# Pad rows stored for whole expert regions ahead of the router, instead of eight placed blocks behind it, in a convolution, attention and mixture-of-experts kernel

**Trace summary.** One profiled execution on the slowest core, in us unless ns is written; L12 is line 12 of the kernel. 1 busy time (PEld: TensorE's weight loads), 2 busy tenths in 40 slices (PEclk: granted clock), 3 DMA queues, 4 the chain that ended last, 5 costly groups with the idle time before them and its releaser, 6 DMA issues. The chain is left out here.

```text
span 285.0 us, 5013 instructions
## 1 busy us (share of the span) xinstructions
PE 252.9 (89%) x1468; PEld 202.5 (71%) x1469; DVE 201.5 (71%) x501; ACT 143.0 (50%) x252; POOL 96.2 (34%) x100
## 2 busy tenths in 40 slices
PE   7669899998997999998487899999999999999960
PEld 5457756654564789997365688777898888888850
DVE  0375876669689889897890599998666767576740
ACT  0162877665215786545419436744636354454520
POOL 3110353234012110117783032533443525353442
PEclk9988999999999899999759999999999999999985
DMA  7399990000029001104474923333333332434221
GB/s 213 87 347 372 386 370 12 0 0 2 0 79 349 17 0 37 39 1 134 153 198 120 312 38 49 57 44 52 57 44 68 46 58 53 56 57 56 38 32 23
DMA packets 24084, 28.89 MB, mean 101 GB/s; under 512 B 4096, under 2 KB 18944, under 8 KB 23936
## 3 DMA queue, kind: packets, MB, share of 16 engines
q1 hardware_dynamic: 16880, 20.25, 22.2%
q0 software_dynamic: 4368, 6.96, 13.7%
q10 hardware_dynamic: 2816, 1.43, 2.1%
HBM read 21.05 MB, written 7.59 MB: 100 GB/s over the span
## 5 line engine op out<-in xcount | busy, mean ns | idle before, releaser
L495 POOL DMA_INDIRECT out<-tiles,ids x23 | 43.3, 1883 | 76.8 <-DMA out<-tiles,ids 48.8
L1264 ACT ACTIVATE parts<-wo_all 128x1024 fp32r (+1 forms) x23 | 24.4, 1062 | 47.5 <-PE bank L993 47.5
L1743 DVE TENSOR_TENSOR parts<-wo_all,parts 128x1024 fp32r<-128x1024 f32 x23 | 28.2, 1226 | 11.6 <-ACT parts L1264 11.5
L960 PE MATMUL bank<-high,parts 128*128 (+1 forms) x92 | 31.0, 418 | 0.9 <-ACT parts L1270 0.9
L528 PE MATMUL bank<-pad_rows 128*128 128x256 f32 x90 | 26.5, 447 | 2.9 <-POOL pad_rows L423 1.1
L964 PE MATMUL bank<-high,parts 128*128 (+1 forms) x92 | 29.0, 396 | 0.0
L450 POOL TENSOR_TENSOR parts<-wv_all,parts 64x512 fp32r<-64x512 f32 x12 | 15.7, 1312 | 35.6 <-DVE parts L1377 24.0
L1396 DVE TENSOR_TENSOR wo_all<-bank,wo_all 128x512 f32<-128x512 f32 x36 | 23.0, 685 | 6.7 <-PE bank L617 5.3
L443 POOL TENSOR_TENSOR rstd<-var_e,neg_half 128x2 f32<-128x2 f32 (+2 forms) x13 | 9.9, 762 | 45.8 <-DVE var_e L1500 24.0
L528 PEld LDWEIGHTS bank<-pad_rows 128*128 128x128 f32 x90 | 19.6, 225 | 6.6 <-DMA routed<-xrow,slot 1.2
L460 POOL DMA_INDIRECT routed<-xrow,slot x16 | 18.7, 1171 | 12.1 <-DVE slot L1639 7.6
(11 more groups left out here) (196 smaller groups left out, 558.7 us busy)
## 6 DMA issues: line engine op xcount, KB each, us to landing
wg_all<-in_w_gate SPq DMA_DIRECT2D x8, 512.0 KB, 9.8
wv_all<-in_w_value SPq DMA_DIRECT2D x8, 512.0 KB, 11.5
wo_all<-in_w_out SPq DMA_DIRECT2D x8, 512.0 KB, 6.8
tiles<-routed SPq DMA_DIRECT2D x24, 132.5 KB, 2.1
sel_om_sb<-in_sel POOLq DMA_DIRECT2D x1, 1152.0 KB, 7.0
x_sb<-in_x SPq DMA_DIRECT2D x4, 256.0 KB, 5.5
out<-t_tok SPq DMA_DIRECT2D x4, 256.0 KB, 2.4
routed<-pad_rows SPq DMA_DIRECT2D x5, 132.5 KB, 4.6
```

The lines of the kernel that those rows point to most:

```text
L495: pool.indirect_dma_start(out, bass.IndirectOffsetOnAxis(ap=ids[:, slot_:slot_ + 1], axis=0), y_moe[:, slot_, :], None, compute_op=ALU.add ...
L960: pe.matmul(o, xgT[:, slot_, 0, k * P:(k + 1) * P], w_high(k), start=(k == 0), stop=False)
L1264: act.activation(wo_r[:, 0, :], wo_all[:, bass.ds(e * (FT * C), FT * C)], ACT.Copy).then_inc(S["wo_hi"], 1)
L1743: dve.tensor_tensor(wo_r[:, 1, :], wo_all[:, bass.ds(e * (FT * C), FT * C)], wo_r[:, 0, :].bitcast(F32), ALU.subtract).then_inc(S["wo_lo"], 1)
```

**Timings so far.**

| | us |
|---|---|
| median of 3 runs | 284.61 |
| lowest and highest | 283.38, 284.95 |
| the profiled execution's own time | 286.85 |
| its span in the trace | 285.0 |
| TensorE busy | 252.9 (89%) |
| VectorE busy | 201.5 (71%) |
| GpSimd busy | 96.2 (34%) |

**Task.**

```python
logits = xf @ gate_w + expert_bias
probs = softmax(logits)
rw, sel = top_k(probs, 2)
rw = rw / (rw.sum(axis=-1, keepdims=True) + 1e-08)
combine = zeros((N, E)).at[arange(N)[:, None], sel].add(rw)
for wg, wv, wo, we in experts:                      # all 8
    hidden = silu(xf @ wg) * (xf @ wv)
    out = out + we[:, None] * (hidden @ wo)
t = t + out                                         # xf = layernorm(t)
```

**Patch.** The eight stores behind the router are gone, and `pad_row` with them. In their place SyncE stores pad rows over all eight regions, one DMA of 1152 rows for each, behind the loads of the first weights. GpSimd waits for these stores before its first scatter, which writes the real rows over them. The semaphore `scat_done` is split in three (tiles 0 to 5, tile 6, tile 7). TensorE's products of zeros before the first read go from 12 + 3 + 3 = 18 to 5 + 3 + 3 + 3 = 14, started by the last slots and spaced by those semaphores; VectorE's next splitting of weights waits for tile 6 having landed, not for the scatters having been issued.

```diff
@@ sync
             sp.dma_start(routed[EMPTY:EMPTY + P, :], pad_rows[:]).then_inc(S["pad_st"], 16)
+            for e in range(NE):
+                region = routed[e * REGION:(e + 1) * REGION, :].rearrange("(a p) c -> p a c", p=P)
+                sp.dma_start(region, pad_rows[:].unsqueeze(1).broadcast_to([P, REGION // P, ROW])).then_inc(S["pad_st"], 16)
...
-            sp.wait_ge(S["pad_row_set"], 1)
-            for e in range(0, NE, 2):
-                row = sp.value_load(pad_row[0:1, e:e + 1], min_val=0, max_val=EMPTY - P)
-                sp.dma_start(routed[bass.ds(row, P), :], pad_rows[:]).then_inc(S["pad_st"], 16)
...
-            sp.wait_ge(S["pad_st"], 16 * (NE + 1))
-            sp.wait_ge(S["scat_done"], 16 * TT * TOPK)
+            sp.wait_ge(S["scattered"], 16 * TOPK * (TT - 2))
+            for i in (TT - 2, TT - 1):
+                sp.wait_ge(S[f"scattered_{i}"], 16 * TOPK)
@@ gpsimd
+            def scattered_of(i):
+                return f"scattered_{i}" if i >= TT - 2 else "scattered"
...
                     pool.indirect_dma_start(routed, bass.IndirectOffsetOnAxis(ap=slot[:, i, k:k + 1], axis=0), xrow[:, i, :],
-                                            None).then_inc(S["scat_done"], 16)
+                                            None).then_inc(S[scattered_of(i)], 16)
...
+            pool.wait_ge(S["pad_st"], 16 * (NE + 1))
             scatter(0)
...
-            pool.sem_inc(S["scat_issued"], 1)
@@ tensor
-            pe.wait_ge(S["pad_row_set"], 1)
-            keep_clock(12, 7)
-            pe.wait_ge(S["scat_issued"], 1)
+            pe.wait_ge(S["slot_set"], len(GROUPS))
+            keep_clock(5, 7)
+            pe.wait_ge(S["scattered"], 16 * TOPK * (TT - 2))
             keep_clock(3, 7)
-            pe.wait_ge(S["scat_done"], 16 * TT * TOPK)
+            pe.wait_ge(S["scattered_6"], 16 * TOPK)
+            keep_clock(3, 7)
+            pe.wait_ge(S["scattered_7"], 16 * TOPK)
             keep_clock(3, 7)
             rows_in(0, 0, landed_at(0))
@@ scalar, behind the last normalisation
-            act.wait_ge(S["pads_set"], 2)
-            act.wait_ge(S["pad_row_set"], 1)
-            for e in range(1, NE, 2):
-                row = act.value_load(pad_row[0:1, e:e + 1], min_val=0, max_val=EMPTY - P)
-                act.dma_start(routed[bass.ds(row, P), :], pad_rows[:]).then_inc(S["pad_st"], 16)
@@ vector
-            dve.tensor_tensor(pad_row[:], count, r0[:, R_BASE:R_BASE + NE], ALU.add).then_inc(S["pad_row_set"], 1)
...
-            dve.wait_ge(S["scat_issued"], 1)
+            dve.wait_ge(S["scattered_6"], 16 * TOPK)
             for n in range(1, LOW_AHEAD):
                 up_low(n)
```

More of the change, by code:

```diff
@@ L262, in conv_attn_moe_kernel @@
         tile_e = sb("tile_e", [1, NX + 1], I32)
-        pad_row = sb("pad_row", [1, NE], I32)
         pad_rows = sb("pad_rows", [P, ROW])
@@ L279, in conv_attn_moe_kernel @@
         tr1 t_cp ln1_var ln1_rs ln1_ab xn1 qk_mm vo_mm fold_mm qk_hi vo_hi qk_lo vo_lo fold_set xt1 xt1_ev xt1_lo q_mm v_mm q_ev q_lo v_ev sc_mm nmax exp_a e_tr e_ev ctx_mm
-        t2_set ln2_var ln2_rs ln2_ab xn2 xt2 xt2_ev lg_mm lg_set lg_sub lg_exp picked_set rank_mm pos_set row_set slot_set cnt_mm table pad_row_set pads_set
-        t2_st pad_st scat_issued scat_done gx0 gx1 gx2 gx3 xg_mm xg_hi xg_lo up_hi up_lo g_mm u_mm silu h_set ht_mm ht_hi ht_lo wo_hi wo_lo yo_mm yo_ev ids_turn ids_set add_turn added
+        t2_set ln2_var ln2_rs ln2_ab xn2 xt2 xt2_ev lg_mm lg_set lg_sub lg_exp picked_set rank_mm pos_set row_set slot_set cnt_mm table pads_set
+        t2_st pad_st scattered scattered_6 scattered_7 gx0 gx1 gx2 gx3 xg_mm xg_hi xg_lo up_hi up_lo g_mm u_mm silu h_set ht_mm ht_hi ht_lo wo_hi wo_lo yo_mm yo_ev ids_turn ids_set add_turn added
         dve_chain zeros_set pool_z woff_z""".split()
@@ L1196, in up_high @@
                 if n == 14:
-                    act.wait_ge(S["scat_done"], 16 * TT * TOPK)
+                    act.wait_ge(S["scattered"], 16 * TOPK * (TT - 2))
+                    for i in (TT - 2, TT - 1):
+                        act.wait_ge(S[f"scattered_{i}"], 16 * TOPK)
                 at = (2 * e + which) * CT * FE
```

**Predicted.** The prediction took the scatters alone to set the pace between router and experts: 284.6 - 3.0 = 281.6 us, with perhaps 0.1 us more from the last landing. It forecast 281.5 us, range 279.9 to 283.9.

**Effect.** New time over old: 0.984, so faster.

The changed kernel took 280.14 us (median of 6 runs, 279.49 to 284.51) beside 284.78 us for the kernel before (6 runs); the ratio is 0.984, with a 95% interval of 0.980 to 0.988. That ratio leaves out the slow run of 284.51 us, which the median holds; by the means of all six runs of each kernel it would be 0.987. Forecast were 281.5 us with a range of 279.9 to 283.9. Timed once more on another occasion, the same two kernels stood at 281.16 and 283.87 us, ratio 0.988 (0.983 to 0.993).

What follows compares the result with a forecast made beforehand.

Steps and rivals of the forecast that it cites:

- these 3.02 us: Between router and experts: the fifteenth scatter's 3.98 us less 0.96 us, all on the path and expected back.
- the two neighbours: Beside the fifteenth scatter: eight pad stores under way and VectorE starting to split weights; either might cause the 3.02 us loss.
- The margin of VectorE's wait: At the last scatters: tile 6 lands some 3 us after GpSimd issued it, with the last two scatters already issued.
- Pad stores, priced at 0.1 us: At the last scatter's landing: perhaps 0.1 us more gained because no pad traffic runs there.
- ScalarE, called off the path: Behind the router: ScalarE, freed of four stores, splits weights earlier, which nothing awaits; no gain counted.
- The stores during the sampling loop: Added stores of about 9.5 MB, 25 to 45 us on idle DMA engines, delay output weight loads; counted as nothing.
- The clock: Before the experts: fourteen products of zeros restore TensorE's full clock; if gaps prevent it, 4 to 5 us lost, 286 us.

**Why the prediction was right, and which of its steps missed.**

The stretch between router and experts had one slow link: of 16 scatters on GpSimd the fifteenth took 3.98 us, its neighbours 0.96. The forecast was that these 3.02 us come back, and 281.5 us. In the trace of the changed kernel that scatter took 0.96 us and the stretch fell from 13.11 to 9.89 us, by 3.22 us. The kernel was timed at 280.14 us (ratio 0.984) and a second time at 281.16 us (ratio 0.988).

That the whole 3.02 us came back in that trace was partly luck: in the second trace of the changed kernel 1.03 us of the stall was there again. And the 4.6 us between the medians of the first occasion are more than the 2.4 to 2.9 us that the traces give to the change (below); the second occasion, with 281.16 us, lies nearer to the forecast.

**Main cause.** VectorE held the scatter, and the change makes VectorE wait. When the only change to the new kernel was to let VectorE split weights beside the last scatters, one of them took 3.93 us again and the time was 284.4 us, that of the kernel before. With no late pad stores but VectorE early, a scatter took 3.17 us; with all late pad stores but VectorE late, every scatter took 0.96 to 1.09 us. Each held scatter, in five traces, ended 0.83 or 0.84 us behind the end of a VectorE instruction that subtracts one SBUF tensor from another: 150.73 and 149.90 us in the kernel before, 149.31 and 148.47 with VectorE early again, 148.61 and 147.77 in the second trace of the changed kernel. The forecast left open which of the two neighbours was to blame. In the kernel before, the last instruction ahead of VectorE's three pieces, and the first and the third of them:

```profile
146.34 0.15 DVE L1734 TENSOR_SCALAR tile_e<-tab 1x16 int32<-1x16 f32 x1
146.42 1.21 DVE L1447 TENSOR_TENSOR wv_low<-wv_all,high 128x1024 fp32r<-128x1024 f32 x1
...
148.69 1.21 DVE L1447 TENSOR_TENSOR wv_low<-wv_all,high 128x1024 fp32r<-128x1024 f32 x1
```

VectorE had a wait there already, on a semaphore that GpSimd's program raises behind its sixteenth scatter. It held nothing back: VectorE went on at 146.42 us without an idle moment, 0.33 us before the fifteenth scatter began. With only the pad stores moved it was the same, 1.14 us before the sixteenth. A semaphore raised by GpSimd's program behind its scatters was thus up before those scatters had run; the new wait is on a landing.

The Trainium skill states such a rule on the page "SBUF — State Buffer", section "Who interferes with whom": a VectorE instruction with two SBUF inputs and a GpSimd instruction that reads SBUF take turns at one shared read interface. The traces agree, with 3.98, 3.93, 3.17 and 1.99 us against 0.96. The same section tells of a probe in which `tensor_tensor` did not hold up a DMA; here, where the scatter also reads its row numbers from SBUF, it did, and the measurement decides. A scatter that had started first was not held: with VectorE 0.17 us behind it, it took 0.96 us and VectorE's instruction 1.22 us, as long as the two that followed; with VectorE 0.12 us behind, in the kernel with only the pad stores moved, 0.96 and 1.20 us. That the scatter needs the interface only in its first tenths of a microsecond would fit this, and the 0.83 us that is left of it after a hold; that is an inference, not a measurement.

**The margin of VectorE's wait, a step that missed.** The forecast had tile 6 landing some 3 us behind its issue, when the last two scatters had been issued. VectorE, released by that landing, started 2.69 and 2.46 us behind the start of tile 6's second scatter in the two traces of the changed kernel; the last scatter started 2.52 and 2.54 us behind it. So in the first trace VectorE came 0.17 us behind the last scatter; in the second 0.08 us ahead of it, and 1.03 us of the stall was back (1.99 us for 0.96). In the trace of the changed kernel with eighteen products it was 0.07 us ahead, with 1.99 us again: two of these three traces hold a third of the stall. The stretch took 9.89 us in the trace without it, and 10.70 and 10.80 us in the two with it.

**Pad stores, priced at 0.1 us, the other step that missed.** The forecast gave the pad traffic perhaps 0.1 us, in the last landing, and took the stall for the whole cost. From the kernel before to the changed one that landing fell by 0.32 us (2.94 to 2.62), and the first read took 0.13 us more. But the late stores had a price of their own, hidden under the stall. With them put back into a buffer that nobody reads, no scatter was held, yet the first read went out 5.56 us behind the start of the last scatter, against 2.71 us in the changed kernel; the time was 284.2 us. With only VectorE's wait changed, the last scatter needed 5.43 us to land where it had needed 2.94, and the ratio was 0.999. So each part alone brought nothing that the runs could tell (0.999 and 1.001), and the two together 1.2 to 1.6%. A forecast of 3 us for VectorE's wait alone, by the same reasoning, would have failed: the interval of that ratio (0.994 to 1.0044) allows 1.7 us at most.

**ScalarE, called off the path.** Freed of four stores, it splits weights earlier, "which nothing awaits". In the kernel before, its last piece ended at 156.04 us and it took up the first rows at 156.57: half a microsecond of room.

```profile
155.00 1.04 ACT L1199 ACTIVATE high<-wv_all 128x1024 fp32r<-128x1024 f32 x1
...
156.57 0.39 ACT L1270 ACTIVATE parts<-bank 128x256 fp32r<-128x256 f32 x1 [0.54 <-PE bank L938]
```

So a gain of 3 us needed ScalarE freed as well. With only VectorE's wait changed the room was 0.11 us. With the stores back it ended its last piece 13.24 us behind the last slots, while in the changed kernel ScalarE takes up the first rows 10.36 us behind them. Had ScalarE kept its stores, some 2.9 us of the gain would have been held there, by that difference; no run gave the stores to SyncE alone.

**The stores during the sampling loop** were counted at nothing, rightly: they move 8 x 1192.5 KB, and the stretch in which they run and its sequel to the router became 0.07 us longer. That they push back the loads of the output weights did not happen: those loads wait for a product of TensorE, and went out at 82.48 us in the kernel before and at 78.30 in the changed one, 56.45 and 56.46 us behind an instruction of VectorE that ends the start of both kernels (26.03 and 21.84 us). The region stores had left the DMA engines by 76 us.

**The clock** came back before the experts, as forecast: the granted clock was 0.50 until 144 us and 1.00 from 146 us, 2.8 us before the first expert product. Fourteen products, unbroken for 9.24 us, sufficed. With eighteen the time was 281.23 us, beside 281.16; that their end would be late by 0.9 us in an execution without a stall is worked out, not shown by the times.

**What the first difference of 4.6 us holds.** In the traces 3.2 us lie in the changed stretch. Much of the rest of what they differ by is the start, up to an instruction of VectorE that all these kernels share, and the start is long or short in kernels of either kind. The table gives when VectorE reached that instruction. The part of the span behind it, which holds the change, falls into two groups, five kernels at 258.1 to 259.0 us and three traces at 256.1 to 256.6 (one trace in each row, us):

| kernel | start | span without it |
|---|---|---|
| before | 26.03 | 258.97 |
| only the pad stores moved | 24.83 | 258.07 |
| only VectorE's wait changed | 21.54 | 258.66 |
| changed, late stores back into a buffer nobody reads | 24.44 | 258.66 |
| changed, VectorE early again | 24.62 | 258.78 |
| changed | 21.84 | 256.06 |
| changed, second trace | 24.63 | 256.57 |
| changed, eighteen products | 23.45 | 256.45 |

So the change is worth 2.4 to 2.9 us behind the start. The medians of the second occasion differ by 2.7 us, and the 4.6 us of the first are more than the change gives, as far as these traces show. What makes the start long or short was not tried.

**What to carry to other kernels.**

When one instruction in a row of equals is slow, list all that runs beside it, and ask of each what it would cost if the other were gone: here a 3 us stall of GpSimd, a landing made 2.5 us later by stores in flight, and ScalarE's own late weights lay over each other, and taking away one alone brought nothing clear of the noise. Keep VectorE work with two SBUF inputs away from GpSimd's DMAs when those are on the path, by a wait that is sure to come behind the last of them and not one that lands 0.1 us to either side; no run here tried such a wait. Check in the trace what a wait holds back: one on a semaphore raised behind the scatters held back nothing here. Stores whose place depends on late data can be made early and unconditional, over everything, where the DMA engines have a stretch of idle time, as they had here.

**What the runs showed of the hardware that was not expected.**

- How many of three back-to-back VectorE instructions a scatter waits through depends on where it starts. Begun 0.33 and 0.39 us into the first, it waited through all three (3.98 and 3.93 us); begun 0.01 us behind the start of the second, through the second and third (3.17 us); but begun 0.07 or 0.08 us behind the start of the first, only through that one (1.99 us), and it ended while the second was running.
- With eight pad stores of 132.5 KB still under way, the last scatter, of 132.5 KB, landed 5.43 us behind its start, beside 2.94 us where they had finished and 2.62 us without them.
- A semaphore that GpSimd's program raises behind its sixteenth scatter was up before the fifteenth had begun (VectorE, which waits for it, went on 0.33 us earlier).
- While the region stores of 1060-byte rows ran, the DMA engines moved 268 to 279 GB/s (windows from 42 to 70 us); under the weight loads before them it was 384 to 387 (24 to 36 us).
